# Eight row blocks turned by VectorE and on-chip transfers instead of TensorE

## The diff under test

The kept input is turned by VectorE instead. Its `transpose` turns each square of 32 x 32 within itself, into a new tile `squares`; ScalarE takes the relu in place; then 16 transfers from SBUF to SBUF, issued by the sync engine, put each square in its place in `kept`. Each moves 32 partitions x 4 runs of 32 floats. A step `move` with 3500 ns on the queue, to which the plan adds 2000 for every transfer, stands in the plan between `keep` and `post_kept`. In the plan it is now the fourth product's `post` that comes after the same block's `add_kept`, where it was its `add`. Two unused rows of `partial` go.

```diff
--- before.py
+++ after.py
@@ -18,6 +18,7 @@
 KT = ROWS // P
 TILES = N // P
 PRODUCTS = 6
+SQUARE = 32
 EPS = 1e-5
 WEIGHTS = 7
 BIASES = 4
@@ -114,7 +115,8 @@
 NORM = [("stats", "DVE", 880, "residual"), ("aggregate", "DVE", 400, "stats"), ("deviation", "ACT", 290, "aggregate"),
         ("normalize", "DVE", 1300, "deviation"), ("high", "ACT", 620, "normalize"), ("low", "DVE", 690, "high")]
 FRONT = [("evacuate", "ANY", 690, None), ("post", "PE", 900, "evacuate")]
-KEEP = [("transpose", "PE", 440, "normalize"), ("keep", "ACT", 620, "transpose"), ("post_kept", "PE", 900, "keep"),
+KEEP = [("turn", "DVE", 690, "normalize"), ("keep", "ACT", 620, "turn"), ("move", "DMA", 3500, "keep"),
+        ("post_kept", "PE", 900, "move"),
         ("add_kept", "DVE", 1380, "post_kept")]
 BIAS = [("bias", "DVE", 690, "post"), ("residual", "DVE", 690, "bias")]
 FOLLOW = {
@@ -130,7 +132,8 @@
 }
 QUARTER, LOAD, HIGH, LOW, SAVE, DEGREE, DEGREE_LOAD, LATENCY = 681, 2900, 1920, 2290, 590, 1260, 1900, 150
 SHARED = {"z": {"post", "post_kept"}, "turned": {"transpose"}}
-RELEASE = {"z": {"bias", "add", "divide", "add_kept"}, "turned": {"keep", "low"}}
+RELEASE = {"z": {"bias", "add", "divide", "add_kept"}, "turned": {"low"}}
+MOVES = [(a, b) for a in range(P // SQUARE) for b in range(P // SQUARE)]
 DEGREE_FIRST, DEGREE_EVERY = 36, 2.45
 
 
@@ -189,7 +192,7 @@
         back = {}
         for step, e, ns, _ in reversed(FOLLOW[p]):
             end = step_due(GROUPS[p, r, "m"][-1] + 1) if p != START else -9000
-            if step in ("add", "add_kept", "post_kept", "keep", "transpose") and p in (2, 3):
+            if step in ("add", "add_kept", "post_kept", "move", "keep", "turn", "transpose") and p in (2, 3):
                 back[step] = end + 12000
             else:
                 goal -= 1.5 * ns + 2 * LATENCY
@@ -207,8 +210,12 @@
                 q, row = ENDED[n - 2]
                 before.add(("low", q, row))
                 if q == 2:
-                    before.add(("transpose", q, row))
-            if step == "add" and p == 3:
+                    before.add(("turn", q, row))
+            if step == "turn" and ENDED[n - 1][0] == 2:
+                before.add(("move", *ENDED[n - 1]))
+            if step == "move" and ENDED[n - 1][0] == 2:
+                before.add(("post_kept", *ENDED[n - 1]))
+            if step == "post" and p == 3:
                 before.add(("add_kept", 2, r))
             if step in latest:
                 before.add(latest[step])
@@ -292,7 +299,7 @@
         g_high = [sbuf(f"g_high{i}", [P, N], F32R) for i in range(2)]
         g_low = [sbuf(f"g_low{i}", [P, N], F32R) for i in range(2)]
         x = sbuf("x", [P, N])
-        partial = sbuf("partial", [P, BLOCKS, ROWS])
+        partial = sbuf("partial", [P, BLOCKS - 2, ROWS])
         raw = sbuf("raw", [P, RAW_SLOTS, KT * ROWS])
         a_high = sbuf("a_high", [P, SPLIT_SLOTS, KT * ROWS], F32R)
         a_low = sbuf("a_low", [P, SPLIT_SLOTS, KT * ROWS], F32R)
@@ -300,6 +307,7 @@
         y = sbuf("y", [P, 2, ROWS])
         t = sbuf("t", [P, 2, ROWS])
         u = sbuf("u", [P, 2, ROWS])
+        squares = sbuf("squares", [P, ROWS])
         kept = sbuf("kept", [P, ROWS])
         w = sbuf("w", [P, WEIGHTS, P])
         b = sbuf("b", [P, BIASES, P])
@@ -348,7 +356,9 @@
         normalized = semaphore("normalized")
         g_high_ready = semaphore("g_high_ready")
         g_ready = semaphore("g_ready")
-        kept_ready = semaphore("kept_ready")
+        squares_turned = semaphore("squares_turned")
+        squares_ready = semaphore("squares_ready")
+        kept_moved = semaphore("kept_moved")
         degree_summed = semaphore("degree_summed")
         degree_ready = semaphore("degree_ready")
         inverse_ready = semaphore("inverse_ready")
@@ -454,11 +464,22 @@
                              adj_rows[tile, :, part * DEGREE_COLS:(part + 1) * DEGREE_COLS]).then_inc(
                                  row_loaded[d % DEGREE_SLOTS], 16)
 
+            def move(p, r):
+
+                n = PLACE["DMA"]["move", p, r]
+                sp.wait_ge(squares_ready, n)
+                if n > 1:
+                    sp.wait_ge(kept_posted, n - 1)
+                for a, b in MOVES:
+                    sp.dma_start(subs(kept[:])[a * SQUARE:(a + 1) * SQUARE, :, b * SQUARE:(b + 1) * SQUARE],
+                                 subs(squares[:])[b * SQUARE:(b + 1) * SQUARE, :, a * SQUARE:(a + 1) * SQUARE]
+                                 ).then_inc(kept_moved, 16)
+
             def load_small(_, __):
                 sp.dma_start(w[:], weights).then_inc(small_loaded, 16)
                 sp.dma_start(b[:], biases).then_inc(small_loaded, 16)
 
-            steps = dict(load=load, x=load_x, small=load_small, degree_load=load_rows)
+            steps = dict(load=load, x=load_x, small=load_small, degree_load=load_rows, move=move)
             for _, step, p, r in ORDER["DMA"]:
                 steps[step](p, r)
             for n, (p, r) in enumerate(ENDED[-BLOCKS:]):
@@ -505,7 +526,7 @@
                 act.wait_ge(block_used, GROUPS[p, r, "n"][-1] + 1)
                 if (p - 1, r) in PARTIAL:
                     act.wait_ge(y_added, PLACE["DVE"]["evacuate", p - 1, r])
-                nc.scalar.activation(partial[:, r, :], acc_bank((p, r, "n")),
+                nc.scalar.activation(partial[:, r - 1, :], acc_bank((p, r, "n")),
                                      ACT.Copy).then_inc(partial_saved, 1)
 
             def deviation(p, r):
@@ -538,10 +559,8 @@
                 step.then_inc(g_high_ready, 1)
 
             def keep(p, r):
-                act.wait_ge(transposed, PLACE["PE"]["transpose", p, r])
-                if PLACE["ACT"]["keep", p, r] > 1:
-                    act.wait_ge(kept_posted, PLACE["ACT"]["keep", p, r] - 1)
-                nc.scalar.activation(kept[:], turned[:], ACT.Relu).then_inc(kept_ready, 1)
+                act.wait_ge(squares_turned, PLACE["DVE"]["turn", p, r])
+                nc.scalar.activation(squares[:], squares[:], ACT.Relu).then_inc(squares_ready, 1)
 
             steps = dict(split_high=split_high, degree=degree, evacuate=evacuate, save=save,
                          deviation=deviation, normalize=normalize, high=high, keep=keep)
@@ -569,7 +588,7 @@
                 dve.wait_ge(partial_saved, PLACE["ACT"]["save", p, r])
                 if last := before(p, r):
                     dve.wait_ge(posted, PLACE["PE"]["post", *last])
-                nc.vector.tensor_tensor(y[:, parity(p, r), :], acc_bank((p, r, "m")), partial[:, r, :],
+                nc.vector.tensor_tensor(y[:, parity(p, r), :], acc_bank((p, r, "m")), partial[:, r - 1, :],
                                         ALU.add).then_inc(y_added, 1)
 
             def bias(p, r):
@@ -621,14 +640,19 @@
                 k = parity(p, r)
                 dve.wait_ge(std_ready, PLACE["ACT"]["deviation", p, r])
                 nc.vector.reciprocal(rstd[:, k, :], std[:, k, :]).then_inc(rstd_ready, 1)
-                if p == 2 and (last := before(p, r)) and last[0] == 2:
-                    dve.wait_ge(transposed, PLACE["PE"]["transpose", *last])
                 dve.wait_ge(rstd_ready, BLOCKS + PLACE["DVE"]["normalize", p, r])
                 for s in range(KT):
                     step = nc.vector.tensor_scalar(subs(u[:, k, :])[:, s, :], subs(columns(x, r))[:, s, :],
                                                    moments[:, k, s, 0:1], rstd[:, k, s:s + 1],
                                                    ALU.subtract, ALU.mult)
                 step.then_inc(normalized, 1)
+
+            def turn(p, r):
+                n = PLACE["DVE"]["turn", p, r]
+                dve.wait_ge(normalized, PLACE["DVE"]["normalize", p, r])
+                if n > 1:
+                    dve.wait_ge(kept_moved, 16 * len(MOVES) * (n - 1))
+                nc.vector.transpose(squares[:], u[:, parity(p, r), :]).then_inc(squares_turned, 1)
 
             def low(p, r):
                 dve.wait_ge(g_high_ready, PLACE["ACT"]["high", p, r])
@@ -669,7 +693,7 @@
                 step.then_inc(out_ready, 1)
 
             steps = dict(split_low=split_low, combine=combine, evacuate=evacuate, bias=bias, residual=residual, add=add,
-                         stats=stats_of, aggregate=aggregate, scale=scale, normalize=normalize, low=low,
+                         stats=stats_of, aggregate=aggregate, scale=scale, normalize=normalize, turn=turn, low=low,
                          add_kept=add_kept, divide=divide)
             for _, step, p, r in ORDER["DVE"]:
                 steps[step](p, r)
@@ -677,18 +701,12 @@
         @block.tensor
         def _(pe):
             def transpose(p, r):
-                source = u[:, parity(p, r), :] if p == 2 else y[:, parity(p, r), :]
+                source = y[:, parity(p, r), :]
                 k = TURNED_ORDER.index((p, r))
-                if p == 2:
-                    pe.wait_ge(normalized, PLACE["DVE"]["normalize", p, r])
```

(10 more changed lines are left out.)

## What the kernel has to compute

```python
h = relu(layernorm(x));  x = x + relu(adj @ (h @ L0_kernel) + L0_bias)
h = relu(layernorm(x))
g = relu(adj @ (h @ W1) + b1);  x = x + relu(adj @ (g @ W2) + b2)
h = relu(layernorm(x))                      # the third layer's input, kept for T_prev
t1 = adj @ h;  t2 = 2.0 * (adj @ t1) - h
x = x + h @ K[0] + t1 @ K[1] + t2 @ K[2] + bias
h = relu(layernorm(x));  x = x + (adj @ h) / adj.sum(-1) @ L3_weight
```

## Where the time went without the edit

| what | value |
|---|---|
| time, median of 3 runs | 1133.72 us (1132.42 to 1135.08) |
| the profiled execution | 1132.17 us |
| its span in the trace | 1130.4 us |
| TensorE matmul busy | 1108.2 us (98%) |
| VectorE busy | 727.2 us (64%) |
| ScalarE busy | 674.7 us (60%) |
| transfers, share of 16 engines | 78.9%, 327.90 MB |
| chain of work that ended last | PE 90%, DVE 4%, DMA 3%, ACT 2% |

### Its profile

How to read it: one execution, slowest core, us unless ns; L and a number is a source line. 1 busy time by engine, 2 the same in 40 slices (tenths; PEclk the granted TensorE clock), 3 DMA queues, 4 the chain that set the end, 5 groups by cost and what they waited for, 6 DMA issues and landing times.

```text
span 1130.4 us, 12642 instructions
## 1 busy us (share of the span) xinstructions
PE 1108.2 (98%) x5120; PEld 921.2 (81%) x5120; DVE 727.2 (64%) x823; ACT 674.7 (60%) x670; POOL 0.7 (0%) x6
## 2 busy tenths in 40 slices
PE   4999999999999999999999999999999999999998
PEld 3778888888888888888888888888888888888886
DVE  6899775665565544777666475544557666549985
ACT  7895666666557665676576566663344443427663
POOL 0000000000000000000000000000000000000000
PEclk9999999999999999999999999999999999999999
DMA  8999798887788989878888897875555665648995
GB/s 332 394 367 371 272 338 315 316 329 277 303 333 318 330 305 334 319 257 301 307 317 322 295 343 283 314 288 200 210 192 215 226 213 197 217 155 335 335 341 217
DMA packets 56219, 328.70 MB, mean 291 GB/s; under 512 B 6241, under 2 KB 6241, under 8 KB 24929
## 3 DMA queue, kind: packets, MB, share of 16 engines
q1 hardware_dynamic: 56160, 327.90, 78.9%
HBM read 325.78 MB, written 2.10 MB: 290 GB/s over the span
## 4 chain that ended last, share of the span: by engine, by line
PE 90%; DVE 4%; DMA 3%; ACT 2%; issue 0%; SPq 0%; DVEq 0%; ACTq 0%
PE acc L741 29%; PE acc L737 28%; PE acc L738 28%; PE z L704 4%; DVE a_low L563 3%; DMA raw<-adj_blocks 2%; ACT a_high L487 1%; DMA adj_row<-adj_rows 1%; PE turned L695 1%; PE z L712 1%; ACT u L520 1%; DVE x L665 0%; DVE g_low L640 0%; DVE u L628 0%; DVE shift L617 0%
## 5 line engine op out<-in xcount | busy, mean ns | idle before, releaser
L563 DVE TENSOR_TENSOR a_low<-raw,a_high 128x2048 fp32r<-128x2048 f32 x244 | 557.6, 2290 | 300.3 <-ACT a_high L487 299.6
L487 ACT ACTIVATE a_high<-raw 128x2048 fp32r<-128x2048 f32 x244 | 466.3, 1913 | 311.1 <-PE acc L741 285.2
L737 PE MATMUL acc<-a_high,g_high 128*128 128x512 f32 x1536 | 604.9, 394 | 14.6 <-DVE g_low L640 14.6
L741 PE MATMUL acc<-a_low,g_high 128*128 128x512 f32 x1536 | 599.7, 390 | 2.8 <-DVE a_low L563 2.6
L738 PE MATMUL acc<-a_high,g_low 128*128 128x512 f32 x1536 | 598.4, 390 | 0.0
L737 PEld LDWEIGHTS acc<-a_high,g_high 128*128 128x128 f32 x1536 | 289.0, 188 | 71.7 <-DVE g_low L640 14.6
L741 PEld LDWEIGHTS acc<-a_low,g_high 128*128 128x128 f32 x1536 | 288.6, 188 | 66.7 <-DVE a_low L563 6.6
L738 PEld LDWEIGHTS acc<-a_high,g_low 128*128 128x128 f32 x1536 | 289.1, 188 | 57.8
L494 ACT ACTIVATE adj_row<-adj_row 128x1024 f32<-128x1024 f32 x128 | 134.2, 1049 | 50.3 <-DMA adj_row<-adj_rows 49.7
L704 PEld LDWEIGHTS z<-w,y 128*128 128x128 f32 x384 | 49.9, 191 | 5.7 <-ACT y L501 1.5
L704 PE MATMUL z<-w,y 128*128 128x128 f32 x384 | 50.7, 275 | 1.0 <-ACT y L501 0.7
(11 more groups left out here) (33 smaller groups left out, 126.3 us busy)
## 6 DMA issues: line engine op xcount, KB each, us to landing
raw<-adj_blocks SPq DMA_DIRECT2D x244, 1024.0 KB, 6.5
adj_row<-adj_rows SPq DMA_DIRECT2D x128, 512.0 KB, 6.4
x<-x_t SPq DMA_DIRECT2D x8, 256.0 KB, 7.4
out_t<-x SPq DMA_DIRECT2D x8, 256.0 KB, 6.8
w<-weights SPq DMA_DIRECT2D x1, 448.0 KB, 7.5
b<-biases SPq DMA_DIRECT2D x1, 256.0 KB, 8.8
```

What stands on the lines that cost most here:

```text
L487: nc.scalar.activation(a_high[:, l % SPLIT_SLOTS, :], raw[:, l % RAW_SLOTS, :], ACT.Copy).then_inc(high_split, 1)
L563: nc.vector.tensor_tensor(a_low[:, l % SPLIT_SLOTS, :], raw[:, l % RAW_SLOTS, :], a_high[:, l % SPLIT_SLOTS, :].bitcast(F32), ALU.subtract ...
L737: nc.tensor.matmul(out, g_high[p % 2][:, g_at], high, start=first and k == 0, stop=False)
L741: step = nc.tensor.matmul(out, g_high[p % 2][:, g_at], low, start=False, stop=last and k == KT - 1)
```

## Timing with the edit

New time over old: 1.0437, so slower.

The changed kernel takes 1182.16 us (median of 6 runs, 1180.05 to 1185.03) where the kernel before takes 1133.04 us (6 runs): a ratio of 1.0437, 95% interval 1.0424 to 1.045. It is 49.1 us slower.

The account below looks back on a forecast made before the run. TensorE, busy almost throughout where the third layer's blocks end, was taken to set the end. 1133.7 - 3.5 for transposes + 16 for waits + 1.5 for loads held up gave about 1148 us, range 1129 to 1175 us.

Parts of the forecast that it names:

- one for one: On TensorE, where the third layer's blocks end: whatever makes it wait is lost in full, whatever leaves its queue is gained.
- Gone: On TensorE: four transposes per block leave its queue, about 0.44 us each block, 3.5 us for eight blocks.
- Issue: On the queue that also issues the loads: one issue takes 0.43 us or less, sixteen take 6 to 7 us.
- Landing behind the loads: 16 KB pieces go behind 1 MB loads on engines 72 to 86 per cent busy; relu to last landing 9 to 11 us.
- The wait left over: TensorE, at the product reading the turned input, waits some 2 us on average beyond the plan's reserve, 16 us in eight blocks.
- The clock: TensorE's clock was taken as full from 480 us; the sum held no cost for a lower clock.
- Loads held up: Loads queued behind the moves have four slots of lead and should cost 1 or 2 us.
- The rival of the prediction: Transfers land in about 6 us, products find their input, only the removed transposes show: 1130 us; faster by over 0.2 per cent 0.24.

## Review

### Why the prediction was wrong

The direction was right and the size was not: 1148 us were forecast, with 1175 as the upper end, and 1182.2 us were measured, 49.1 us slower than before where 15 were expected.

The main cause is that sixteen small transfers hold the queue that issues them for 10.25 to 12.1 us per block, while the plan that orders the work of every engine counts them as 3.5 us (5.65 us to landing, with what it adds). TensorE takes its list in order and so stands 33.8 us in eight waits for the turned input, and the lower clock behind these waits costs about 18 us more. With the plan's number alone raised to 10.3 us, all transfers kept, the kernel takes 1132.9 us, the time of before. With eight of the sixteen transfers left out and the plan unchanged it takes 1133.4 us.

Two steps of the prediction failed. The wait was mis-sized, 16 us where 33.8 were measured; and a wait was taken to be lost "one for one", with nothing for the clock, where the clock took some 18 us on top. With 33.8 in place of 16 the sum would still have given 1165.5 us, inside the range; it is the missing clock that carried the time out of it.

The terms:

- *Gone: 3.5 us of transposes, all of it gained.* With the waits out of the way TensorE's busy time is 2.7 us lower, but the span is not: between 500 and 700 us it stood 3.5 us where before it stood 0.3. These are short waits for VectorE, 2.5 us of them for the low halves of `adj`. No run isolates what makes them late, so the gain never showed. VectorE, said to be busy for about 60 per cent, was at 78% before the change from 480 to 510 us (23.29 of 30) and at 60% from 540 on; nothing shows that its eight turns of 0.71 us cost time.
- *Issue: 6 to 7 us per block, taken from the 0.43 us of a load.* Too low: these issues take 0.60 us each and stand 0.64 us apart, 10.25 us for sixteen and 10.8 in the mean of the blocks. The Trainium skill, "DMA: Bandwidth & Descriptors", "Anatomy of one DMA", has about 50 ns for the sequencer's part of a transfer issued by GpSimd, and a small and variable time for its descriptors. When GpSimd issued these, each issue took 548 ns in the trace, and the measurement decides. The same page's "Rules for kernel authors" advises to join small transfers and calls those under 64 KB mostly overhead. These are 16 KB and agree: 0.64 us of queue each.
- *Landing behind the loads.* Not so: 1.8 us in the median where 6.4 us is a load's. While the queue issues the small pieces it issues no load, and the transfer engines were busy for 17% from 510 to 515 us, not for 72 to 86. So the last piece landed, and the product could start, 11.5 to 13.4 us after the relu, 12.1 in the mean, where 9 to 11 were estimated. That the estimate came so near is luck: too long a landing offset a good part of too short an issue.
- *The wait left over: 2 us per block.* The plan reckoned with 5.65 us, so 9 to 11 us leave 3.4 to 5.4, and 1.4 to 3.4 of that was taken as what the plan holds in hand, without a row to show it. It was a fair guess: 12.1 less 5.65 is 6.5 us, the waits were 1.8 to 5.9 us and 4.2 in the mean, so the plan held 2.2 us. But with so much of the excess covered, the 2 us by which the estimated landing was too early doubled the wait, from 16 to 33.8 us in all.
- *The clock: no term at all.* After each wait TensorE runs at 1.2 GHz (granted clock 0.50) for 3 to 5 us. With the waits filled by useless matmuls the clock stays at 0.998 and the kernel is 12.7 us faster, at 1169.5 us, although fill and rest of wait take 5.0 us longer than the wait did: the clock costs about 17.7 us. By TensorE's busy time, 1125.9 us against 1105.5 with the plan's number mended, it is 20.4.
- *Loads held up: 1 or 2 us.* In the changed kernel this shows nothing: waits and clock make 33.8 + 17.7 = 51.5 us, which is all of the 49.1. But the reason given, four slots of lead, was wrong. With the wait at the product taken away, the input turned only within the squares, the kernel still took 1164.5 us: the sync queue, with over 10 us of issue per block and some 22 us in all of standing for the relu ahead of it, delays the loads of the rows of `adj`, which have two slots, not four, and ScalarE stands at them in its fixed order. With GpSimd issuing the transfers in that kernel it took 1138.9 us. So the blocked queue makes a second limit of about 25 us, which by the sum above does not add to the wait at the product but lies behind it. The wait alone is enough for the whole loss: with GpSimd issuing, no load blocked and nothing left out, TensorE waited 69.6 us for the transfers and the kernel took 1218.0 us.

The rival of the prediction, that only the removed transposes show, at 1130 us, needed transfers that land in 6 us. They took twice that; and where nothing waited for them the time was 1132.9 us, not 1130.

### What to carry to other kernels

Count a transfer twice: what it takes from issue to landing, and what its issue takes from the queue, and look what else stands in that queue. Here 128 issues of 0.64 us, counted at a third of that in the plan, cost 49 us; counted in full they cost nothing that the time shows, and neither do their 2 MB of data. Where engines run fixed lists from a plan, a wrong duration in the plan can cost far more than the operation itself. And price a wait of TensorE with the low clock behind it, here 2.2 us on each 4.2 us of waiting.

### What the runs showed of the hardware

- An issue from the sync engine took 0.33 to 0.43 us in the median for a load of 512 KB or 1 MB, and 0.60 us for 16 KB in rows of 128 bytes from SBUF to SBUF (minimum 586 ns). The transfer landed after 1.8 us in the median, 4.9 at most.
- Issued by GpSimd, each took 548 ns with gaps of up to 7.7 us between them, and landed after 4.0 to 4.4 us in the median, without slowing the loads measurably (6.3 to 6.8 us to landing where it was 6.4 to 6.5).
- Waits of 2.8 to 5.9 us each brought TensorE's clock to 1.2 GHz; a wait of 1.80 us was followed by products 0.23 us apart in the kernel with filled waits, but in the changed kernel's last block by matmuls 0.43 us apart, from 1.5 us after the wait on and for about 3 us.
- VectorE's turn of 128x512 took 0.71 us, the 0.7 us that was assumed.
